# Attention scores on two 64-row halves of TensorE, given in turn, in a macaron block (mixture of experts, attention, mixture of experts)

### What does this kernel compute?

```python
def reference(x, Wq, Wk, Wv, Wo, bo, gate_w, gate_b, w0, b0, w1, b1, w2, b2):   # x: 16 x 256 x 128, float32
    def attn(x):                                  # 16 heads of 4, on the left 64 channels
        left = x[..., :64]
        q, k, v = ((left @ W.T).reshape(16, 256, 16, 4) for W in (Wq, Wk, Wv))
        energy = jnp.einsum('nqhd,nkhd->nqkh', q, k)
        att = jax.nn.softmax(energy / 8 ** 0.5, axis=2)
        return jnp.einsum('nqkh,nkhd->nqhd', att, v).reshape(16, 256, 64) @ Wo.T + bo

    def ffn(x):                                   # 8 experts, the best 2 of each token, hidden size 256
        top_v, top_i = jax.lax.top_k(xt @ gate_w.T + gate_b, 2)
        act = (xt @ w0.T + b0) * silu(xt @ w1.T + b1)
        return (softmax(top_v) * chosen(act @ w2.T + b2, top_i)).sum(axis=1)   # the two chosen experts

    x = x + 0.5 * ffn(layernorm(x))
    x = x + attn(layernorm(x))
    return x + 0.5 * ffn(layernorm(x))
```

### Which lines change?

The 16 heads are no longer side by side on partitions 0 to 25 of an operand; heads 0 to 7 lie on partitions 0 to 25 and heads 8 to 15 on partitions 64 to 89, and each score matmul names its half of the array's rows. Row scores take the heads in another order, the upper half first, so that in each turn the column matmuls use one half and the row matmuls the other, and the four are given alternately: column, row, column, row. The operand loads of a batch become twelve DMAs of half the size, the maxima's rows four, and the sync queue gives the operands ahead of the maxima. The projection of a batch is made at turn 13 of the step two ahead of it, and no longer at turn 3 of the step before it; the value operand gets a fifth buffer. In the experts' blocks, the list work of the sync engine is spread over four steps. Left out below: the argument of `tails_of`, the calls that follow from it, and the same shifts of a turn on VectorE and before the first step.

```diff
...
+    def sp_owners(sp, q):
+        part, js = some(q)
...
     def rows_of(table, at):
...
-    def sp_list(sp, part):
-        if closed(part):
-            for at in route["tails_of"](sp, part):
-                sp.dma_start(rows_of(x_rows[REGION_OF[part] % 2], at), const["no_rows"][:]).then_inc(tails, 16)
-        sp.wait_ge(route["list_ready"], 3 * (part + 1))
-        sp_starts(sp, first_block(part))
+    def sp_list(sp, part, quarters=range(4)):
+        for n in quarters:
+            if n < 2 and closed(part):
+                experts = range(n * E // 2, (n + 1) * E // 2)
+                for at in route["tails_of"](sp, part, experts):
+                    sp.dma_start(rows_of(x_rows[REGION_OF[part] % 2], at), const["no_rows"][:]).then_inc(tails, 16)
+            if n == 2:
+                sp.wait_ge(route["list_ready"], 3 * (part + 1))
+                sp_starts(sp, first_block(part))
+            if n == 3:
+                sp_owners(sp, first_block(part))
...
         for part, at in lists.items():
-            if q == at:
-                sp_list(sp, part)
+            if q - at in range(4):
+                sp_list(sp, part, (q - at,))
...
-    SA = (0, 1) * 8
+    SA = (0, 1)
+    HH = NH // 2
     def sb(n, shape, dt=F32):
...
     def sem(n):
...
-    YG = 4
+    YG, VR = 4, 5
...
-    AT = dict(project=3, xT=8, mT=2, otok1=6, oTs=10, out=12, otok0=11, values3=1, values0=5)
-    BATCH = dict(project=1, xT=2, mT=-1, otok1=-3, oTs=-3, out=-3, otok0=-2)
+    AT = dict(xT=8, otok0=11, project=13, mT=2, otok1=6, oTs=10, out=12, values3=1, values0=5)
+    BATCH = dict(project=2, xT=2, mT=-1, otok1=-3, oTs=-3, out=-3, otok0=-2)
     def misc_uses(s, bank):
...
-        for name in ("project", "xT", "otok0") if bank == MISC_A else ("mT", "otok1", "oTs", "out"):
+        for name in ("xT", "otok0", "project") if bank == MISC_A else ("mT", "otok1", "oTs", "out"):
...
-    def pe_cols(pe, b, sl, h):
+    def half(t, r):
+        return t[r * P // 2:(r + 1) * P // 2]
+    def row_unit(k):
+        r = 1 - k // HH
+        pair, qc = divmod(k % HH, 2)
+        return r * HH // 2 + pair, qc
+    def pe_cols(pe, b, sl, h, kc):
...
-        if h == 0:
-            wait(pe, m_in, 32 * (b + 1))
-        if not first(n, 2):
-            wait(pe, exp_done, n - 1)
-        for kc in range(2):
-            mm = pe.matmul(ps[:, SBK[h % 2], kc * S:(kc + 1) * S], ka[sl][:, h, kc * P:(kc + 1) * P],
-                           qa[sl][:, h, :], start=True, stop=True)
-        mm.then_inc(cols_ready, 1)
-    def pe_rows(pe, b, sl, k):
-        pair, qc = divmod(k, 2)
-        if k == 0:
-            wait(pe, ops_in, 16 * 6 * (b + 1))
-            if first(b, 4):
-                wait(pe, ones_in, 16 * (b + 1))
-        ago = (SA[:k][::-1] + SA[::-1]).index(SA[k]) + 1
+        if kc == 0:
+            if h == 0:
+                wait(pe, m_in, 64 * (b + 1))
+            if not first(n, 2):
+                wait(pe, exp_done, n - 1)
+        r, at = divmod(h, HH)
+        mm = pe.matmul(ps[:, SBK[h % 2], kc * S:(kc + 1) * S], half(ka[sl], r)[:, at, kc * P:(kc + 1) * P],
+                       half(qa[sl], r)[:, at, :], start=True, stop=True, tile_position=(r * P // 2, 0))
+        if kc:
+            mm.then_inc(cols_ready, 1)
+    def pe_rows(pe, b, sl, k, j):
+        pair, qc = row_unit(k)
...
-        if not first(n, ago):
-            wait(pe, max_done, n - ago + 1)
-        for j in range(2):
-            h = 2 * pair + j
-            mm = pe.matmul(ps[:, SA[k], j * S:(j + 1) * S],
-                           qa[sl][:, h, qc * P:(qc + 1) * P], ka[sl][:, h, :], start=True, stop=True)
-        mm.then_inc(rows_ready, 1)
-    def pe_values(pe, b, sl, g):
+        if j == 0:
+            if k == 0:
+                wait(pe, ops_in, 16 * 12 * (b + 1))
+                if first(b, 4):
+                    wait(pe, ones_in, 32 * (b + 1))
+            if not first(n, 2):
+                wait(pe, max_done, n - 1)
+        r, at = divmod(2 * pair + j, HH)
+        mm = pe.matmul(ps[:, SA[k % 2], j * S:(j + 1) * S], half(qa[sl], r)[:, at, qc * P:(qc + 1) * P],
+                       half(ka[sl], r)[:, at, :], start=True, stop=True, tile_position=(r * P // 2, 0))
+        if j:
+            mm.then_inc(rows_ready, 1)
+    def pe_values(pe, b, g):
...
     def pe_step(pe, s, sl):
         for k in range(UR):
-            if valid(s - 2):
-                pe_cols(pe, s - 2, (sl - 2) % 4, k)
-            if k == AT["project"] and valid(s + 1):
-                pe_project(pe, s + 1)
+            for i in range(2):
+                if valid(s - 2):
+                    pe_cols(pe, s - 2, (sl - 2) % 4, k, i)
+                if valid(s):
+                    pe_rows(pe, s, sl, k, i)
...
-            if valid(s):
-                pe_rows(pe, s, sl, k)
+            if k == AT["project"] and valid(s + 2):
+                pe_project(pe, s + 2)
             if k == AT["values3"] and valid(s - 3):
-                pe_values(pe, s - 3, (sl - 3) % 4, 3)
+                pe_values(pe, s - 3, 3)
             if k - AT["values0"] in (0, NJ, 2 * NJ) and valid(s - 2):
-                pe_values(pe, s - 2, (sl - 2) % 4, (k - AT["values0"]) // NJ)
+                pe_values(pe, s - 2, (k - AT["values0"]) // NJ)
...
     def act_mT(act, b):
...
         if not first(b):
-            wait(act, m_in, 32 * b)
+            wait(act, m_in, 64 * b)
...
-    def act_project(act, b, sl):
+    def act_project(act, b):
...
-        if not first(b, 4):
-            wait(act, pv_done, HG * (b - 3))
+        if not first(b, VR):
+            wait(act, pv_done, HG * (b - VR + 1))
...
-        nc.scalar.activation(va[sl][:, :, :, 0:DH],
+        nc.scalar.activation(va[b % VR][:, :, :, 0:DH],
...
-            if k == 3 and valid(s + 1):
-                act_project(act, s + 1, (sl + 1) % 4)
...
-            if k == 4 and valid(s + 1):
-                act_piece1(act, s + 1)
...
+            if k == 13 and valid(s + 2):
+                act_project(act, s + 2)
+            if k == 14 and valid(s + 2):
+                act_piece1(act, s + 2)
...
     def pool_step(pool, s, sl):
+        if valid(s + 1):
+            pool_piece2(pool, s + 1)
...
-        if valid(s + 1):
-            pool_piece2(pool, s + 1)
...
+        elif s + 2 < VR:
+            pool_values_init(pool, s + 2)
...
     def dve_max(dve, b, k):
-        pair, qc = divmod(k, 2)
+        pair, qc = row_unit(k)
...
-                                ps[:, SA[k], :].rearrange("p (j t) -> p j t", t=S),
+                                ps[:, SA[k % 2], :].rearrange("p (j t) -> p j t", t=S),
...
     def sp_operands(sp, b, sl):
+        wait(sp, rows_ready, UR * (b - 1) + 1)
...
-        kq = kq_dram[b].rearrange("a i (d h) t -> a i d (h t)", d=DH)
-        kv, qv = (t[sl].rearrange("p h t -> p (h t)") for t in (ka, qa))
-        r = 0
-        for n in (3, 2, 1):
-            sp.dma_start(kv[r:r + n * DH, :], kq[0:n, 0]).then_inc(ops_in, 16)
-            r += n * DH
-        r = 0
-        for piece, n in enumerate((3, 2)):
-            sp.dma_start(qv[r:r + n * DH, :], kq[piece, 1].unsqueeze(0).broadcast_to([n, DH, NH * S])).then_inc(ops_in, 16)
-            r += n * DH
-        rows = kq_dram[b].rearrange("a i (d h) t -> (a i d) (h t)", d=DH)
-        sp.dma_start(qv[r:KM, :], rows[5 * DH:5 * DH + KM - r]).then_inc(ops_in, 16)
+        for r in range(2):
+            heads = slice(r * HH * S, (r + 1) * HH * S)
+            kq = kq_dram[b].rearrange("a i (d h) t -> a i d (h t)", d=DH)[:, :, :, heads]
+            kv, qv = (half(t[sl], r).rearrange("p h t -> p (h t)") for t in (ka, qa))
+            at = 0
+            for n in (3, 2, 1):
+                sp.dma_start(kv[at:at + n * DH, :], kq[0:n, 0]).then_inc(ops_in, 16)
+                at += n * DH
+            at = 0
+            for piece, n in enumerate((3, 2)):
+                sp.dma_start(qv[at:at + n * DH, :], kq[piece, 1].unsqueeze(0).broadcast_to([n, DH, HH * S])).then_inc(ops_in, 16)
+                at += n * DH
+            rows = kq_dram[b].rearrange("a i (d h) t -> (a i d) (h t)", d=DH)[5 * DH:5 * DH + KM - at, heads]
+            sp.dma_start(qv[at:KM, :], rows).then_inc(ops_in, 16)
     def sp_max(sp, b, sl):
...
         for i in range(KM - KP):
-            sp.dma_start(qa[sl][KP + i:KP + i + 1], mT[NH * i:NH * i + NH, :]).then_inc(m_in, 16)
+            for r in range(2):
+                at = NH * i + HH * r
+                sp.dma_start(half(qa[sl], r)[KP + i:KP + i + 1], mT[at:at + HH, :]).then_inc(m_in, 16)
     def sp_step(sp, s, sl):
-        if valid(s - 1):
-            sp_max(sp, s - 1, (sl - 1) % 4)
...
+        if valid(s - 1):
+            sp_max(sp, s - 1, (sl - 1) % 4)
     def pe_before(pe):
...
+        pe_project(pe, 1)
     def act_before(act):
...
-        act_project(act, 0, 0)
+        act_project(act, 0)
...
+        act_project(act, 1)
+        act_piece1(act, 1)
...
             for i in range(4):
```

(20 more changed lines are left out.)

### What did one profiled run look like?

The page is one execution under the profiler, slowest core; times in us unless marked ns, Lnnn a source line. Parts: engine busy times, 40 slices in busy tenths (PEclk is TensorE's granted clock), DMA queues, the critical chain, the costliest instruction groups (busy, mean ns, idle before and its releaser), DMA issues. The chain is left out here.

```text
span 744.0 us, 14392 instructions
## 1 busy us (share of the span) xinstructions
PE 577.7 (78%) x4460; PEld 435.0 (58%) x4460; DVE 434.3 (58%) x1607; ACT 349.6 (47%) x806; POOL 378.7 (51%) x419
## 2 busy tenths in 40 slices
PE   3429998999941467998888888888887795999950
PEld 2317887989930124555555555555544695898940
DVE  6664462323332376778888888887762562444425
ACT  2004454545520013666666666666575362555630
POOL 4877750000037877555476767442231576666653
PEclk9999999999975555999999999999999798999985
DMA  9547656454410111111121212111100555555528
GB/s 289 163 126 253 195 187 203 143 198 155 146 43 28 61 57 50 54 54 51 46 67 61 65 63 67 47 55 56 35 17 15 165 171 166 171 177 172 174 71 307
DMA packets 65027, 86.01 MB, mean 116 GB/s; under 512 B 11097, under 2 KB 46649, under 8 KB 64153
## 3 DMA queue, kind: packets, MB, share of 16 engines
q1 hardware_dynamic: 52184, 63.29, 26.2%
q0 software_dynamic: 8640, 17.97, 7.6%
q10 hardware_dynamic: 4128, 3.83, 1.5%
HBM read 31.85 MB, written 30.56 MB: 84 GB/s over the span
## 5 line engine op out<-in xcount | busy, mean ns | idle before, releaser
L1168 DVE TENSOR_REDUCE attn_nm<-ps 128x2 f32<-128x512 f32 x256 | 169.0, 685 | 59.5 <-PE ps L887 56.5
L991 ACT ACTIVATE attn_pt<-ps 128x512 f32<-128x512 f32 x256 | 146.4, 594 | 73.2 <-PE ps L871 70.0
L671 DVE SCALAR_TENSOR_TENSOR experts_act<-ps,route_cols,experts_silu 128x256 f32<-128x256 f32 x170 | 81.7, 483 | 159.8 <-ACT experts_silu L635 159.0
L603 PE MATMUL ps<-experts_xT,experts_w 128*128 128x256 f32 x680 | 169.3, 393 | 0.0
L379 POOL DMA_INDIRECT x_rows<-route_xn,route_rows x128 | 125.4, 979 | 51.7 <-issue 35.0
L887 PE MATMUL ps<-attn_ka,attn_qa 128*128 128x256 bf16 x512 | 106.4, 295 | 45.9 <-DMA attn_qa<-kq_pieces 27.4
L603 PEld LDWEIGHTS ps<-experts_xT,experts_w 128*128 128x128 f32 x680 | 125.4, 195 | 15.0
L635 ACT ACTIVATE experts_silu<-ps,route_cols 128x256 f32<-128x256 f32 x170 | 80.3, 473 | 75.3 <-PE ps L603 75.0
L871 PE MATMUL ps<-attn_qa,attn_ka 128*128 128x256 bf16 x512 | 99.3, 278 | 4.4 <-ACT attn_pt L991 2.4
L614 PE MATMUL ps<-w_table,experts_act 128*128 x680 | 100.7, 284 | 1.6 <-ACT experts_y_tokens L652 0.9
L707 POOL DMA_INDIRECT y_tokens<-experts_y_tokens,experts_to x78 | 75.4, 966 | 45.2 <-ACT experts_y_tokens L652 31.5
(11 more groups left out here) (165 smaller groups left out, 715.8 us busy)
## 6 DMA issues: line engine op xcount, KB each, us to landing
experts_w<-w_table SPq DMA_DIRECT2D x85, 256.0 KB, 2.7
experts_x<-x_rows SPq DMA_DIRECT2D x85, 132.0 KB
y_rows<-experts_y_tokens SPq DMA_DIRECT2D x46, 128.0 KB, 2.0
x_rows<-no_rows SPq DMA_DIRECT2D x24, 132.0 KB
kq_pieces<-attn_kqp SPq DMA_DIRECT2D x16, 192.0 KB
x_rows<-route_xn,route_rows POOLq DMA_INDIRECT x128
second_y<-y_tokens SPq DMA_DIRECT2D x8, 256.0 KB, 6.5
second_y<-y_tokens ACTq DMA_DIRECT2D x8, 256.0 KB, 7.0
```

Source lines behind the costliest of these rows:

```text
L603: mm = pe.matmul(ps[:, q % 2 * 2 + k, w * SLOTS:(w + 1) * SLOTS], m["w"][:, q % WR, at + k * P:at + (k + 1) * P], m["xT"][:, q % 2], start ...
L671: nc.vector.scalar_tensor_tensor(out=m["act"][:, q % 2, k], in0=ps[:, q % 2 * 2 + k, SLOTS:2 * SLOTS], scalar=route["col"](part, at, CH + ...
L991: nc.scalar.activation(pt[:, g % 2, j, :], ps[:, SBK[h % 2], :], ACT.Exp, scale=SCALE).then_inc(exp_done, 1)
L1168: nc.vector.tensor_reduce(nm[:, qc, 2 * pair:2 * pair + 2], ps[:, SA[k], :].rearrange("p (j t) -> p j t", t=S), AX.X, ALU.max, negate=True ...
```

### What were the times without the change?

| | before |
|---|---|
| time, median of 3 (lowest to highest) | 747.98 us (746.53 to 749.12) |
| profiled execution: own time, span | 745.77 us, 744.0 us |
| busy over the span: TensorE, VectorE, ScalarE, GpSimd | 578, 434, 350, 379 us |
| attention: first row scores to last | 252.3 to 542.3 us |
| TensorE busy in six stretches of 30 us from 320 | 26.2, 26.6, 27.0, 26.2, 27.1, 26.0 us |
| VectorE busy in the same | 24.7, 24.6, 25.9, 25.8, 24.7, 26.9 us |
| granted TensorE clock: 240 to 290 us, 320 to 560 us | 0.50, 1.00 |

### What did the forecast say?

TensorE's in-order work bounds attention steps before, VectorE after pairing. Some 23 us from 14 steps and 2 us from the first three, the list under 1 us: 748 - 25 = 723, leaned to 725 us, range 708 to 745.

### Faster or slower?

Run time went down by 1.9%.

| | before | after |
|---|---|---|
| time, median of 10 (lowest to highest) | 747.65 us (744.76 to 750.61) | 733.10 us (729.78 to 737.42) |
| ratio after / before (95% interval) | | 0.9808 (0.9779 to 0.9837) |
| profiled execution: own time, span | 745.77, 744.0 us | 738.59, 736.7 us |
| mean granted TensorE clock | 0.917 | 0.890 |

The kernel is 14.5 us faster. The two profiled executions lie only 7.2 us apart, since the one of after lies above the ten that were timed. Among the executions of after the time follows the mean granted clock: 738.59 us at 0.890 (the profiled one), 735.27 us at 0.898, 732.28 us at 0.902 and 729.82 us at 0.906.

What follows compares the result with a forecast made beforehand.

Steps and rivals of the forecast that it cites:

- the pairs and the shorter steps: Attention's 14 full steps: 15.9 us a step after pairing score matmuls, 1.7 us less, 23 us in all.
- A column and a row matmul can run together: Attention scores on opposite array halves: they overlap; perfect pairing frees 3.4 us of TensorE a step, leaving 12.1 us of work.
- 1.7 us less a step: Attention's full steps: from 17.56 to 15.9 us each, keeping some VectorE idle; 23 us over 14 steps.
- VectorE's floor at 14.4 us: Attention step: once pairing frees TensorE, VectorE's busy share, 24.63/30 of 17.56 us, bounds it; the change takes none away.
- The list portions are worth under 1 us: Sync engine's list work in the experts' blocks: spreading it over steps gains under 1 us.
- The first three steps may give 2 us: Start of attention: the first three steps, paced by operand loads, may give 2 us together.
- They should land just in time: Sync queue in attention: maxima's rows, behind twelve operand issues of 0.64 us (7.7 us), should still arrive in time.
- The way to a slower end: Attention: no row-group overlap, 64 matmuls still 6.8 us, bank waits, late maxima adding 0.5 us a step: 755 us; slower 0.12.

### Why was the prediction right in sign and range and wrong in its parts?

The forecast was 725 us, in a range of 708 to 745; measured were 733.1 us, 14.5 us less than before (ratio 0.9808, interval 0.9779 to 0.9837). It gave 23 us to the pairs and the shorter steps, 2 us to the first steps and under 1 us to the list. The time lies in the range, but the pairs and steps that the forecast counted on didn't bring it there; in that it was luck.

**The main cause.** The gain is the list work in portions and the projection and operand loads made sooner. The kernel with these parts of the change, but all heads on the same partitions, all score matmuls over 128 rows and no pairs, took 733.57 us (ratio 0.9802, interval 0.9760 to 0.9844), the same as the whole change within these intervals. Of it the list alone is 0.87% (742.77 us, some 6.5 us), and putting the list back into one step in the changed kernel cost 0.8% (739.96 us). The ratios 0.9913 and 0.9802 leave 1.1%, some 8 us, to the projection and loads together with what moved along with them: the operands ahead of the maxima, a fifth value buffer, and TensorE's row scores ahead of its other work in each turn. In the traces TensorE's waits for operand loads went from 27.4 us before (9.8 of them ahead of the first step) to 8.3 us after the change and 7.4 us in the kernel without pairs, all of it ahead of the first step. That these waits carry the 8 us is likely, but no run takes these parts one by one. That the pairs and halves add nothing on balance is shown by the kernel without them; it doesn't mean that nothing happened there.

**"A column and a row matmul can run together" was right.** In the trace after, both start at 417.41 us and the next two at 417.53 us, where before two column matmuls took 0.21 us until the row matmuls behind them could start.

**"1.7 us less a step" was wrong, at two places.**

First, the step was mis-sized. The forecast took 17.56 us for every step from two instructions in neighbouring steps, and set VectorE's floor at 14.4 us. From step 5 on (a step reaches here from one copy of a batch's maxima to the next) steps in fact alternate, 16.8 us and 20.25 us, since every second one carries the router's work, and VectorE is busy 14.6 and 17.0 us in them; steps 3 and 4 took 16.9 and 17.2 us. At the full clock the paired steps 4, 8 and 9 took 15.75 us (from 17.23), 16.97 us (from 16.79) and 18.62 us (from 20.25). Only part of this is the pairs' doing: without pairs and with all rows the same steps took 16.63, 17.42 and 19.21 us. Pairing by itself is worth 0.88, 0.45 and 0.59 us; over two, four and five such steps, with 1.0 us in the last two (31.8 against 32.8 us), that is an estimated 7.5 us in all, a third of the 23 us.

Second, the forecast left TensorE's clock out, though the page before showed both levels. After the change it fell from 2.4 to 1.2 GHz seven times between 300 and 530 us, and not once before. Where the same step was seen with and without such a stretch it took 17.2 against 15.75 us and 20.58 against 18.62 us; two of the first sort and five of the second make 12.7 us by this estimate. In that execution this is more than the 7.5 us that pairing gave, and it is paid in the very steps that it shortened: steps 3 to 13 took 203.3 us before and 205.2 us after. The execution is the slowest on record of the changed kernel (738.59 us, mean clock 0.890, where the fastest had 729.78 us and 0.906). In a typical one the stretches cost less, and the two about cancel, since the medians with and without pairs are 733.10 and 733.57 us. With both scores on one half, one at a time, the kernel took 777.57 us; with the same order and waits and all 128 rows used (these scores add two heads each) it took 736.21 us, at 1.00 in nearly all steps. So matmuls that use half of the rows bring the mean clock down. Idle time has its part as well. In the changed kernel the pairs are done early, TensorE waits for VectorE (busy 0.64 us of 2.0 between 416 and 418 us), and the clock goes down at 418 us. On one half it went down behind a busy time of 1.35 of 2.0 us, and then stayed at 1.2 GHz for 34.2 us with TensorE busy for 33.84 of them. How the two share in each fall is not settled. Two ways to keep the clock up with extra matmuls made the stretches fewer (five and three left of seven), but cost more than they gave: 740.03 and 741.81 us.

By the Trainium skill, "TensorE: Matmul & The Clock Gate", part 1, the gate follows how busy the engine has been of late. The idle ahead of 418 us agrees; the run on one half, with 34.2 us at 1.2 GHz and the engine busy 33.84 us of them, doesn't, if busy means instructions in work, and the measurement decides.

**"The list portions are worth under 1 us" was wrong.** It rested on no row of the second mixture. There the sync engine sent eight DMAs to the tails of the experts' regions and read the list into registers in one go. The two reads took 2.75 and 2.12 us, and the next load of gathered rows came 5.2 us after the last tail; TensorE stood for 7.63 us, the largest of its waits for a load in that stage. In portions this became waits of 0.7 to 0.9 us, and the stage 6.5 us shorter (128.4 to 121.9 us between its first and last scatter).

**"The first three steps may give 2 us" was too little, and its other side was missed.** Steps 1 and 2 went from 39.0 to 33.2 us, but they begin 5.0 us later. With the list alone in portions they began 2.4 us later than before, and in the changed kernel with the list whole again 3.0 us later (269.3 against 266.3 us), each by one trace. The second projection ahead of the first step would fit the 3.0 us, but no run isolated it. The last two steps gave another 4.0 us, from 35.8 to 31.8 us; the kernel without pairs has 3.0 of them (32.8 us).

**"They should land just in time" was right.** Between 310 and 530 us TensorE waited once for the maxima's rows after the change, 0.7 us, and never for the operands, for which it had waited 9.1 us before. It was closer than it looks: with twelve loads and the projection at its old place TensorE waited 36.0 us for them in that stretch and the kernel took 795.89 us.

**The way to a slower end** (no overlap of the halves, 755 us) was not what happened, and it had the wrong price. Without overlap but over all 128 rows the changed kernel took 736.21 us, still faster than before. With both scores on one half it took 777.57 us, and the difference is the clock, which the forecast had at nothing.

### What carries over to other kernels?

Packing two matmuls into the halves of TensorE shortens its work only while its clock holds: read the granted clock step by step after such a change, and compare a whole kernel that doesn't pack but has all other parts of the change. Before pricing a step of a pipeline, measure several, since work of another stage may ride on every second one. And look at what a queue's owner does between two issues: register reads and DMA issues in one piece, which no busy time shows, held up TensorE for 7.6 us.

### What did the hardware show that was not expected?

- The same matmuls, in the same order, on 64 rows instead of 128 and one at a time: 777.57 against 736.21 us, with step 6 at a mean granted clock of 0.59 against 1.00 and TensorE busy 24.28 us of 25.38 and 16.19 us of 17.72. On 64 rows the clock stayed at 1.2 GHz for 34.2 us in which TensorE was busy for 33.84 us.
- Two score matmuls on opposite halves and different banks started within 0.01 us of each other, though both write all 128 partitions.
- A matmul on 64 rows that follows one on 128 rows starts 0.21 to 0.22 us after it (400.69 to 400.91 us in the kernel with a filler over all rows; both write the same place), where one on 64 rows that follows another to the same place starts 0.11 us after it (408.30 and 408.41 us in the kernel with the first column matmul twice). The other way round it is 0.20 us (400.49 to 400.69 us). By the Trainium skill, "TensorEngine Tiling (Array Packing)", key properties, a change of tiling mode drains the engine; these traces agree, with some 0.1 us more at each change.
